# Attention output of a macaron block with the features on the partitions instead of the tokens

## The edit

In the attention output the features now lie on the partitions. The tile that comes back from DRAM is transposed first; TensorE then computes the centred values (a product with `ident - same_head / 16`) and the sums of squares of each head (a product with `same_head`, which spreads each sum over all 16 partitions of the head); ScalarE takes the root of the whole 128 x 256 tile and VectorE its reciprocal. `ln_w`, `ln_b` and `norm_w` are columns, one value per partition, and enter as the scalar of VectorE operations. The queries come from the scan's own `qt`, which already has features on the partitions, so they are neither stored by `attention_inputs` nor loaded back. `attention_inputs` computes the gate transposed, two products of 128 columns in place of one of 256. The transpose before Wo is gone. GpSimd only multiplies by the gate. The scan's outputs are stored by twice as many transfers of half the size, in the natural order of features.

The lines removed from `attention_output` are left out of the diff; they stand in the kernel before.

```diff
@@ -87,7 +87,7 @@
         S["xln_d"] = dram("xln_d", [T, D])
         S["res_d"] = dram("res_d", [ROWS, D])
         x1_d = dram("x1_d", [T, D])
-        S["q_d"], S["gate_d"] = dram("q_d", [T, D]), dram("gate_d", [T, D])
+        S["gate_d"] = dram("gate_d", [T, D])
         S["r_d"], S["qh_d"] = dram("r_d", [T, D]), dram("qh_d", [T, D])
...
@@ -837,14 +837,10 @@
             sp.dma_start(w_q[:], d["w_q"]).then_inc(w_in, 16)
             sp.dma_start(w_g2, d["w_g2"]).then_inc(w_in, 16)
             sp.wait_ge(w_in, 48)
-            q_rows = S["q_d"].rearrange("(j p) n -> j p n", p=P)
             gate_rows = S["gate_d"].rearrange("(j p) n -> j p n", p=P)
             for j in range(NT):
-                sp.wait_ge(q_ready, 2 * (j + 1))
-                sp.dma_start(q_rows[j], q[:, 0:D]).then_inc(q_out, 16)
                 sp.wait_ge(gate_ready, j + 1)
                 sp.dma_start(gate_rows[j], gate[:]).then_inc(gate_out, 16)
-            sp.wait_ge(q_out, 16 * NT)
             sp.wait_ge(gate_out, 16 * NT)

         @block.vector
...
@@ -891,7 +887,6 @@
                 act.copy(g1, ps_g1[IR:IR + H, 0:P]).then_inc(g1_ready, 1)
                 act.wait_ge(q_ps, j + 1)
                 if j:
-                    act.wait_ge(q_out, 16 * j)
...
@@ -950,7 +945,9 @@
                 pe.wait_ge(g1_ready, j + 1)
                 if j:
                     pe.wait_ge(gate_ready, j)
-                pe.matmul(ps_gate[:, 0:D], g1, w_g2, start=True, stop=True).then_inc(gate_ps, 1)
+                for f in range(DH):
+                    mm = pe.matmul(ps_gate[:, f * P:(f + 1) * P], w_g2[:, f * P:(f + 1) * P], g1, start=True, stop=True)
+                mm.then_inc(gate_ps, 1)
...
@@ -1074,16 +1071,17 @@


 PAIR = 2 * DK
-def qh_rows(S, h, j):
-    return S["qh_d"].rearrange("(j i c) (h n) -> h j c i n", j=NT, c=C, n=PAIR)[h, j]
-def outputs(r, h, j):
-    return r[h * C:(h + 1) * C, j * CT:(j + 1) * CT, :]
+GATE_AT = 9904 - NT * D
+def qh_rows(S, h, f, j):
+    return S["qh_d"].rearrange("(j i c) (f h n) -> h f j c i n", j=NT, c=C, f=2, n=DK)[h, f, j]
+def outputs(r, h, f, j):
+    return r[h * C:(h + 1) * C, j * CT:(j + 1) * CT, f * DK:(f + 1) * DK]
...
-                sp.wait_ge(o_out, 16 * HH * (j + 1))
+                    for f in range(2):
+                        sp.dma_start(qh_rows(S, h, f, j), outputs(r, h, f, j)).then_inc(o_out, 16)
+                sp.wait_ge(o_out, 16 * HH * 2 * (j + 1))
                 sp.dma_start(tiles(kt)[:, j, :], rows(S["qh_d"])[j]).then_inc(loaded_back, 16)
-                sp.dma_start(tiles(qt)[:, j, :], rows(S["q_d"])[j]).then_inc(loaded_back, 16)
                 sp.dma_start(tiles(r)[:, j, :], rows(x1_d)[j]).then_inc(loaded_back, 16)
-            sp.wait_ge(loaded_back, 16 * (1 + 3 * (NT - 1)))
+            sp.wait_ge(loaded_back, 16 * (1 + 2 * (NT - 1)))

         @block.gpsimd
...


 def attention_output(nc, S, d, x1_d):

...
+    V = carve(S["work"][:, 0:GATE_AT], [
+        ("qh", (NT, D)), ("qt", (NC, 2 * C)), ("r", (NC, 2 * DK)), ("w_o", (DH, D)), ("centre", (P,)),
+        ("cols", (3 * DH,)), ("eps", (1,)), ("sq", (2, D)), ("std", (2, D))])
+    qh, r, w_o, cols, sq, std = (V[n] for n in ("qh", "r", "w_o", "cols", "sq", "std"))
     gate = S["gate"]
+    w_col, b_col, norm_col = ([cols[:, n * DH + f:n * DH + f + 1] for f in range(DH)] for n in range(3))
     x1 = r.rearrange("p i n -> p (i n)").rearrange("p (j n) -> p j n", j=NT)
...
     bank = S["bank"]
+    ps_t, ps_c, ps_v1, ps_v2, ps_y = bank[0:2], bank[2:4], bank[4], bank[5], bank[6:8]
     g = lambda n: S["sem"](f"att_{n}" if f"att_{n}" in ATT_AGAIN else f"out_{n}")
...
+    o_out, qh_in, x1_in, row_in, made = g("o_out"), g("qh_in"), g("x1_in"), g("row_in"), g("made")
+    t_ps, t_ready, c_ps, sq1_ready, v1_ps, std1_ready = (
+        g("t_ps"), g("t_ready"), g("c_ps"), g("sq1_ready"), g("v1_ps"), g("std1_ready"))
+    scaled, o_ready, gated, sq2_ready, v2_ps, std2_ready = (
+        g("scaled"), g("o_ready"), g("gated"), g("sq2_ready"), g("v2_ps"), g("std2_ready"))
+    unit, y_ps, added, step, w_in = g("unit"), g("y_ps"), g("added"), g("step"), g("w_in")
+    half = lambda t, j, f: t[:, j, f * P:(f + 1) * P]
+    by_chunk = lambda t: t.rearrange("p (r c) -> p r c", c=C)
+    q_half = lambda j, f: V["qt"][:, j * CT:(j + 1) * CT, f * C:(f + 1) * C]
     with nc.Block() as block:
         @block.sync
         def _(sp):
...
+            sp.dma_start(cols, d["cols"]).then_inc(row_in, 16)
+            sp.dma_start(w_o, d["w_o"]).then_inc(w_in, 16)
             for h in range(HH):
...
+                for f in range(2):
+                    sp.dma_start(qh_rows(S, h, f, NT - 1), outputs(r, h, f, NT - 1)).then_inc(o_out, 16)
             last = lambda t: t.rearrange("(j p) n -> j p n", p=P)[NT - 1]
...
+            sp.wait_ge(o_out, 16 * HH * 2)
             sp.dma_start(qh[:, NT - 1, :], last(S["qh_d"])).then_inc(qh_in, 16)
...
             sp.dma_start(x1[:, NT - 1, :], last(x1_d)).then_inc(x1_in, 16)
+        @block.gpsimd
+        def _(pool):
+            for j in range(NT):
+                pool.wait_ge(o_ready, j + 1)
+                pool.tensor_tensor(qh[:, j, :], qh[:, j, :], gate[:, j, :], ALU.mult).then_inc(gated, 1)

         @block.scalar
         def _(act):
...
+            def t_copy(j):
+                act.wait_ge(t_ps, j + 1)
+                act.copy(qh[:, j, :], ps_t[j % 2][:, 0:D]).then_inc(t_ready, 1)
+            def first(j):
+                act.wait_ge(c_ps, j + 1)
+                if j:
+                    act.wait_ge(v1_ps, j)
+                act.activation(sq[:, 0], ps_c[j % 2][:, 0:D], ACT.Square).then_inc(sq1_ready, 1)
+                act.wait_ge(v1_ps, j + 1)
+                if j:
+                    act.wait_ge(scaled, j)
                 else:
...
+                    act.wait_ge(made, 2)
+                act.activation(std[:, 0], ps_v1[:, 0:D], ACT.Sqrt, bias=V["eps"], scale=1.0 / DK
+                               ).then_inc(std1_ready, 1)
+            def second(j):
+                act.wait_ge(gated, j + 1)
+                if j:
+                    act.wait_ge(v2_ps, j)
+                act.activation(sq[:, 1], qh[:, j, :], ACT.Square).then_inc(sq2_ready, 1)
+                act.wait_ge(v2_ps, j + 1)
+                if j:
+                    act.wait_ge(unit, j)
+                act.activation(std[:, 1], ps_v2[:, 0:D], ACT.Sqrt, bias=V["eps"], scale=1.0 / DK
+                               ).then_inc(std2_ready, 1)
+            t_copy(0)
+            first(0)
+            t_copy(1)
+            for j in range(NT):
+                if j + 1 < NT:
+                    first(j + 1)
+                if j + 2 < NT:
+                    t_copy(j + 2)
+                second(j)

         @block.vector
         def _(dve):
@@ -1534,74 +1511,95 @@
...
                 ins.then_inc(step, 1)
                 dve.wait_ge(step, n[0])

...
+            dve.memset(V["eps"], EPS).then_inc(made, 1)
+            dve.scalar_tensor_tensor(out=V["centre"], in0=S["same_head"][:], scalar=-1.0 / DK, in1=S["ident"][:],
+                                     op0=ALU.mult, op1=ALU.add).then_inc(made, 1)
+            dve.wait_ge(row_in, 16)
+            for j in range(NT + 1):
+                if j < NT:
+                    dve.wait_ge(std1_ready, j + 1)
+                    then(dve.reciprocal(std[:, 0], std[:, 0]))
+                    for f in range(DH):
+                        dve.scalar_tensor_tensor(out=half(qh, j, f), in0=ps_c[j % 2][:, f * P:(f + 1) * P],
+                                                 scalar=w_col[f], in1=std[:, 0, f * P:(f + 1) * P], op0=ALU.mult,
+                                                 op1=ALU.mult).then_inc(step if f == 0 else scaled, 1)
+                    n[0] += 1
+                    dve.wait_ge(step, n[0])
+                    for f in range(DH):
+                        if f:
+                            dve.wait_ge(scaled, j + 1)
+                        ins = dve.scalar_tensor_tensor(out=by_chunk(half(qh, j, f)), in0=by_chunk(half(qh, j, f)),
+                                                       scalar=b_col[f], in1=q_half(j, f), op0=ALU.add, op1=ALU.add)
+                    ins.then_inc(o_ready, 1)
+                if j >= 2:
+                    dve.wait_ge(y_ps, j - 1)
+                    dve.tensor_tensor(qh[:, j - 2, :], x1[:, j - 2, :], ps_y[j % 2][:, 0:D], ALU.add).then_inc(added, 1)
+                if j >= 1:
+                    dve.wait_ge(std2_ready, j)
+                    then(dve.reciprocal(std[:, 1], std[:, 1]))
+                    for f in range(DH):
+                        ins = dve.scalar_tensor_tensor(out=half(qh, j - 1, f), in0=half(qh, j - 1, f),
+                                                       scalar=norm_col[f], in1=std[:, 1, f * P:(f + 1) * P],
+                                                       op0=ALU.mult, op1=ALU.mult)
+                    ins.then_inc(unit, 1)
             dve.wait_ge(x1_in, 16)
...
```

(161 more changed lines are left out.)

## The program it belongs to

```python
def _ln(x, g, b):                      # over the 16 features of a head
    mu = jnp.mean(x, -1, keepdims=True)
    var = jnp.var(x, -1, keepdims=True)
    xhat = (x - mu) * jax.lax.rsqrt(var + EPS)
    return g * xhat + b
...
    qh = jnp.einsum('bchd,bhde->bche', qi, S) - jnp.einsum('bhcs,bshe->bche', A, v_new)
    o = qi + _ln(qh, w, b)
...
gate = x @ Wg1 @ Wg2
og = o * jax.nn.sigmoid(gate.reshape(B, T, H, Dh))
og = og * jax.lax.rsqrt(jnp.mean(og * og, -1, keepdims=True) + EPS)
o = og.reshape(B, T, D) * norm_w
return o @ Wo
```

## Where the time went without the edit

| what | value |
|---|---|
| median of 3 runs | 840.07 us |
| the profiled execution, its own time | 836.27 us |
| span of its trace | 834.5 us |
| TensorE / VectorE / ScalarE / GpSimd busy, whole span | 74% / 52% / 27% / 46% |
| the attention output, from its first VectorE operation to the end of the stage (542.1 to 586.1) | 44.0 us |
| VectorE / TensorE / ScalarE / GpSimd busy in it | 33.76 / 15.06 / 12.11 / 20.97 us |
| granted TensorE clock in it | 0.58 of full speed |

### Profiler output for the unedited kernel

The page is one execution under the profiler, slowest core; times in us unless marked ns, Lnnn a source line. Parts: engine busy times, 40 slices in busy tenths (PEclk is TensorE's granted clock), DMA queues, the critical chain, the costliest instruction groups (busy, mean ns, idle before and its releaser), DMA issues. The chain is left out here.

```text
span 834.5 us, 25465 instructions
## 1 busy us (share of the span) xinstructions
PE 614.1 (74%) x8376; PEld 467.4 (56%) x8377; DVE 437.6 (52%) x1871; ACT 228.2 (27%) x830; POOL 386.9 (46%) x549
## 2 busy tenths in 40 slices
PE   4988999999924971356666666515888999999970
PEld 4665777777713540255555555514666777777750
DVE  4651222222226357388888888886563222222226
ACT  1422333333302440022222222213331333333320
POOL 4267777777520014122222222272056777777730
PEclk8799999999976995555555555556799999999995
DMA  7994232233035111900001100020101322233207
GB/s 267 368 375 113 89 92 82 85 88 66 15 125 174 58 51 51 100 5 24 25 25 25 26 7 22 23 52 0 51 1 34 103 81 84 89 87 86 39 1 251
DMA packets 55431, 69.69 MB, mean 84 GB/s; under 512 B 26294, under 2 KB 47510, under 8 KB 54304
## 3 DMA queue, kind: packets, MB, share of 16 engines
q1 hardware_dynamic: 39216, 37.55, 15.1%
q0 software_dynamic: 12096, 24.95, 10.7%
q10 hardware_dynamic: 4080, 6.69, 2.3%
HBM read 52.35 MB, written 24.90 MB: 93 GB/s over the span
## 5 line engine op out<-in xcount | busy, mean ns | idle before, releaser
L704 PE MATMUL bank<-w_gu,work 128*128 x504 | 184.7, 489 | 2.9 <-ACT work L666 2.9
L1263 PE MATMUL bank<-work 32*32 32x16 f32 x6112 | 120.7, 227 | 84.6 <-issue 32.8
L1263 PEld LDWEIGHTS bank<-work 32*32 32x32 f32 x6112 | 110.4, 152 | 94.8 <-issue 94.7
L626 POOL DMA_INDIRECT res_d<-work,put x126 | 127.2, 1010 | 57.7 <-DVE work L656 45.2
L620 POOL DMA_INDIRECT work<-xln_d,take x126 | 122.5, 972 | 41.4 <-issue 27.7
L649 DVE TENSOR_TENSOR work<-work,bank 128x192 f32<-128x192 f32 x126 | 44.6, 354 | 169.5 <-ACT work L675 169.5
L704 PEld LDWEIGHTS bank<-w_gu,work 128*128 128x128 f32 x504 | 93.7, 190 | 46.6 <-issue 7.2
L675 ACT ACTIVATE work<-bank 128x192 f32<-128x192 f32 x126 | 41.6, 330 | 217.7 <-PE bank L704 217.7
L656 DVE COPY work<-bank 128x256 f32<-128x256 f32 x126 | 53.5, 425 | 75.4 <-PE bank L726 75.4
L1171 POOL TENSOR_TENSOR work<-work,own_head 128x64 f32<-128x64 f32 x64 | 20.4, 320 | 156.1 <-DVE work L1359 132.1
L724 PE MATMUL bank<-w_d,work 128*128 x252 | 75.6, 382 | 0.7 <-DVE work L656 0.7
(11 more groups left out here) (212 smaller groups left out, 945.5 us busy)
## 6 DMA issues: line engine op xcount, KB each, us to landing
w_gu<-w_gu_in SPq DMA_DIRECT2D x3, 3456.0 KB, 25.1
work<-res_d SPq DMA_DIRECT2D x16, 512.0 KB, 6.8
w_d<-w_d_in SPq DMA_DIRECT2D x3, 1152.0 KB, 28.5
xln_d<-work SPq DMA_DIRECT2D x16, 128.0 KB, 1.8
work<-xln_d,take POOLq DMA_INDIRECT x126
res_d<-work,put POOLq DMA_INDIRECT x126, 2.4
w_gu<-w_gu_in ACTq DMA_DIRECT2D x1, 1920.0 KB, 11.6
w_d<-w_d_in SPq DMA_DIRECT2D x3, 576.0 KB, 31.5
```

Of the source, the lines that this page charges most:

```text
L626: pool.indirect_dma_start(S["res_d"], bass.IndirectOffsetOnAxis(ap=S["put"][:, s:s + 1], axis=0), y[:, s % RING, :], None, bounds_check=la ...
L704: mm = pe.matmul(ps_gu[u % 2][:, 0:2 * I], xt[:, u % 2, f * P:(f + 1) * P], S["w_gu"][:, bass.ds(e, 1), f * 2 * I:(f + 1) * 2 * I], start= ...
L1263: mm = pe.matmul(out[q, f], lhs[q, f], rhs[q, f], start=start and f == 0, stop=stop and f == 1, skip_group_check=True, tile_position=(b, b))
```

## Timing with the edit

Change in run time: +1.1%.

| | before | after |
|---|---|---|
| median | 841.48 us (4 runs, 839.54 to 845.88) | 851.59 us (4 runs, 850.57 to 853.31) |
| ratio | | 1.0112, 95% interval 1.0077 to 1.0147: slower, by 1.1% |
| span of the trace | 834.5 us | 850.8 us |
| start of the output stage to the start of the next | 542.09 to 586.35: 44.3 us | 546.55 to 602.64: 56.1 us |

The account below looks back on a forecast made before the run. VectorE's work, mainly wide reciprocals, was taken to bound the output stage: 44 us for eight tiles, about 4.5 fill and 3 to 4 drain, about 53 us, 9 more. Forecast 849 us, range 845 to 853.

Parts of the forecast that it names:

- The price of the reciprocal: Output stage, VectorE: some 6.2 ns a column, about 1.75 us at 256 columns, sixteen times, 28 us.
- VectorE's work per tile: Output stage: reciprocals 3.5, six 128-column operations about 1.5, one addition 0.4: 5.4 to 5.6 us.
- The stage: Output stage: lasts 44.0 us before, overlapped by nothing else; predicted about 53 us, 9 more.
- a fill of 4.5: Start of the output stage: transposes through root before the first reciprocal, at the slow clock, about 4.5 us.
- eight tiles in 44: Output stage: VectorE's 5.4 to 5.6 us per tile makes 44 us for eight tiles.
- a drain of 3 to 4: End of the output stage: last gate, sum, root, projection and addition leave VectorE idle 3 to 4 us.
- the risk that was named and not put into the sum: Output stage: while the clock is low, TensorE could add 1 or 2 us.
- "The other parts pay nothing": Outside the output stage: the rest of the change should gain nothing; the transposed gate costs TensorE much the same.
- The dropped query store: Attention inputs: dropping it is free, as TensorE, not the store, releases the sigmoid that must wait for it.
- The doubled output stores: Scan: they hide under it; the last tile's are wanted only about 25 us into the new output stage.
- The strongest way to a faster kernel: Output stage: wide reciprocals at 0.42 us, stage about 38 us, time 834 us; chance of faster 0.04.

Follow-up runs that it names:

- the four edited versions: The changed kernel with both reciprocals cut to 16 columns (833.04 us), only the first (846.25 us), only the second (837.42 us), or four extra TensorE products per tile (848.11 us).

## Review

### Why the prediction was right

- **Main cause.** The change made the kernel 10 us slower because its output stage takes full-width reciprocals on VectorE: sixteen of 128x256 at 1.75 us, 28.0 us, where six narrow ones took 2.5 us in total. The sums of squares of a head, one value per token and head before, are now spread over the head's 16 partitions, so VectorE inverts sixteen times as many values. VectorE's other work fell by 15 us, which leaves it busy for 10.5 us more (33.8 to 44.3). With the sixteen cut to 16 columns (the rest of their columns left out) and all else kept, the stage fell from 56.1 to 38.4 us, below the 44.3 of the kernel before, and the time from 851.6 to 833.0 us. Some 2 us of that fall go to the TensorE clock, which rose along with it: extra products that raised the granted clock from 0.71 to 0.85 and left the reciprocals wide shortened the stage by 2.0 us.
- **The price of the reciprocal** had been drawn as a line through 16, 64 and 128 columns (0.254, 0.553, 0.953 us) out to 256: 1.75 us. Measured: 1.750 and 1.751 us. The Trainium skill, "VectorE: DVE Perf Modes", section "First, the fixed hardware budget", says that VectorE does the reciprocal by iterative divide operations with a repeat count of 8. The trace is in line with it, with 6.2 ns a column where an addition of 256 columns takes 0.42 us in all; that the repeats are what costs the time is shown by no run here.
- **VectorE's work per tile**, estimated at 5.4 to 5.6 us and taken to set the pace, was 5.47 us with no wait wherever the projection ran at the full TensorE clock. That it set the pace holds only narrowly. The ring through projection, second sums, root, second reciprocal and last products takes 4.6 us at the full clock and 5.93 where the projection ran at the half, which the forecast did not work out. Cutting only the first reciprocal of each tile to 16 columns shortened the stage by 5.9 us, cutting only the second by 13.3, for equal VectorE time; 2.7 us of that difference are two tiles at the half clock.
- **The stage** was put at 53 us, 9 more than before, and took 56.1, 11.8 more. Its own terms, a fill of 4.5, eight tiles in 44 and a drain of 3 to 4, add up to 52 at their middles. The step that was too small is what stands around VectorE's work. The fill was 4.75 us, and the work 44.5. VectorE then waited 0.88 us for the second tile's root, which was left out; 1.1 us (0.36, 0.37 and 0.36) in three tiles whose projection ran at half the TensorE clock; and 4.6 us in the drain (1.40, 0.94 and 2.24), not 3 to 4, the last of them behind a projection at the half clock (1.3 us behind one at the full clock, with both reciprocals cut). The slow clock thus cost some 2 us, the size of the risk that was named and not put into the sum. The reason given for it was wrong: TensorE was to need nearly 6 us per tile itself, but in a tile of 5.93 us it was busy for 4.45, and the time went into the ring.
- **"The other parts pay nothing"** was wrong, by luck in the helpful direction. The dropped query store was free as said: the inputs' sigmoid is still released by TensorE, after the same 0.86 us of waiting, every 4.60 us against 4.58. The doubled output stores hid under the scan, as far as one trace of each kernel tells: 207.5 us against 206.6, and 205.2 to 208.3 in the traces of the four edited versions. But the second block of the inputs (normalised keys, targets), whose code is the same, became 1.9 us shorter. The two misses, 2.8 us too little in the stage and 1.9 us too much here, largely cancel, so 9 us more came closer to the 10.1 measured than its terms deserved.
- **The strongest way to a faster kernel**, wide reciprocals at the pace of an addition, was put at a stage of 38 us and 834 us. With the reciprocals nearly taken out (0.25 us each) it is 38.4 us and 833.0 us. So the turned layout by itself isn't what costs: without the wide reciprocals it is 5.8 us faster than the old stage. Which part of it gives the 5.8 us was not tried. The means and sums by TensorE are one candidate. Another is that GpSimd does little now: in the old stage a VectorE multiplication of 128x256 with both inputs in SBUF took 0.94 us as the median of eight, while GpSimd worked beside it, and 0.42 us later in the stage, after GpSimd had finished.

### What to carry to other kernels

When a statistic is spread by a matrix product over the rows that share it, every operation on it afterwards pays for all the copies; count the slow ones, a reciprocal above all, before the layout is turned. Price an operation at the size it will have, from two or three sizes in the trace: a line through them was right to 1%, while the cost of a common operation of that size would have been off by four. And before an engine's busy time is called the limit, add up the longest ring through the other engines, since here the same 11.4 us of VectorE work was worth 13.3 us in the ring and 5.9 outside it, 2.7 us of the difference through the TensorE clock.

### What the runs showed of the hardware that was not expected

- A GpSimd subtraction of 128x256 that usually takes 0.72 us lasted 3.82 us when it began while VectorE ran multiplications and subtractions with two inputs back to back at 0.42 us each, about as long as that run went on. Where the two alternated, in the kernel before, VectorE's took 0.94 us and GpSimd's about 0.8 to 0.9. The two cases differ in when GpSimd began: its weights landed 3.0 us after their issue in the kernel before and 4.0 in the changed one; in the changed kernel and in its four edited versions GpSimd began 4.4 to 4.7 us into the block and its first operation took 3.58 to 3.83 us, in the one trace of the kernel before 3.5 and 0.77. That points to the change, but neither the start nor the reason why the load lands later was tried by itself, and both stay open. The Trainium skill, "GPSIMD Engine Reference", section "Specifications", says that GpSimd's SBUF interfaces are shared with VectorE, with contention where a VectorE instruction has two SBUF inputs; the trace agrees, with the 0.94 us of VectorE and the 3.82 us of GpSimd above.
- TensorE's granted clock went up and down from tile to tile though its work was the same in each: the four passes of the projection took 2.07, 1.13, 2.07, 1.13 and 1.13 us in five tiles that followed each other, with TensorE idle for 0.9 to 2.3 us before them. With four small extra products per tile before it, the projection took 1.13 us in seven tiles of eight; with only the second reciprocal of each tile cut and no extra products, in all eight.
